# Order of three transposing DMAs on one queue: z of batch 2 between the two planes of h

**Profiler page.** One profiled execution on the slowest core, in us unless ns is written; L12 is line 12 of the kernel. 1 busy time (PEld: TensorE's weight loads), 2 busy tenths in 40 slices (PEclk: granted clock), 3 DMA queues, 4 the chain that ended last, 5 costly groups with the idle time before them and its releaser, 6 DMA issues.

```text
span 194.6 us, 4286 instructions
## 1 busy us (share of the span) xinstructions
PE 185.7 (95%) x1394; PEld 162.2 (83%) x1394; DVE 134.6 (69%) x472; ACT 123.7 (64%) x265; POOL 42.8 (22%) x64
## 2 busy tenths in 40 slices
PE   7799999998999999899999999999999999999991
PEld 2699999995569989789989899899899899677651
DVE  1465555555886199878787887988956607688893
ACT  3554544434777777668769588476685679399440
POOL 2000000001322375272481562422020200020000
PEclk9999999999999999999999999999999999999999
DMA  5573433000000432509345134004003000013436
GB/s 140 118 180 53 92 70 68 0 0 2 0 2 3 82 80 67 100 3 99 64 30 105 34 71 91 2 0 81 0 16 68 0 3 0 0 60 100 158 113 203
DMA packets 34216, 11.46 MB, mean 59 GB/s; under 512 B 27128, under 2 KB 34136, under 8 KB 34200
## 3 DMA queue, kind: packets, MB, share of 16 engines
q1 hardware_dynamic: 33510, 10.61, 25.4%
q10 hardware_dynamic: 690, 0.65, 1.0%
HBM read 3.48 MB, written 3.06 MB: 34 GB/s over the span
## 4 chain that ended last, share of the span: by engine, by line
PE 82%; DVE 9%; ACT 3%; issue 2%; DMA 1%; SPq 1%; POOL 0%; DVEq 0%; ACTq 0%
PE bank L632 28%; PE bank L483 16%; PE bank L612 6%; PE bank L666 5%; PE bank L593 4%; PE bank L594 4%; PE bank L592 4%; PE bank L431 3%; PE bank L653 3%; PE bank L654 2%; DMA zt<-z_split 1%; PE bank L570 1%; PE bank L448 1%; PE bank L452 1%; PE bank L725 1%
## 5 line engine op out<-in xcount | busy, mean ns | idle before, releaser
L632 PE MATMUL bank<-z,e 128*128 128x129 f32 (+3 forms) x576 | 71.5, 274 | 0.0
L632 PEld LDWEIGHTS bank<-z,e 128*128 128x128 f32 (+3 forms) x576 | 68.2, 187 | 0.4
L853 ACT ACTIVATE e<-bank,shift_c 128x746 f32<-128x746 f32 (+5 forms) x48 | 29.6, 620 | 24.9 <-PE bank L594 14.5
L797 ACT ACTIVATE y<-bank,bias_c 128x373 f32 (+1 forms) x16 | 9.2, 572 | 18.5 <-PE bank L483 18.5
L862 ACT ACTIVATE e<-bank 128x640 f32<-128x640 f32 (+4 forms) x40 | 19.2, 481 | 2.4 <-PE bank L612 2.2
L593 PE MATMUL bank<-zt 128*128 128x373 f16 (+2 forms) x72 | 20.6, 286 | 0.1
L594 PE MATMUL bank<-zt 128*128 128x373 f16 (+2 forms) x72 | 20.6, 286 | 0.0
L925 ACT ACTIVATE g<-bank,fc_bias 128x374 f32<-128x374 f32 x32 | 15.7, 579 | 7.4 <-PE bank L654 7.3
L592 PE MATMUL bank<-zt 128*128 128x373 f16 (+2 forms) x70 | 19.5, 286 | 0.9 <-DMA zt<-z_split 0.9
L612 PE MATMUL bank<-ident,e 128*128 128x128 f32 (+3 forms) x120 | 20.1, 276 | 0.2 <-ACT e L853 0.2
L877 ACT ACTIVATE n<-h,ln_off,ln_rstd 128x128 f32<-128x128 f32 x48 | 20.0, 487 | 0.0
(11 more groups left out here) (152 smaller groups left out, 332.8 us busy)
## 6 DMA issues: line engine op xcount, KB each, us to landing
out<-r SPq DMA_DIRECT2D x7, 256.0 KB
xin<-in_x SPq DMA_DIRECT2D x8, 160.0 KB
out<-r SPq DMA_DIRECT2D x7, 117.0 KB
xin<-in_x SPq DMA_DIRECT2D x8, 74.4 KB
xin<-in_x SPq DMA_DIRECT2D x16, 32.0 KB
fc_rows<-in_L_ffn_fc_w SPq DMA_DIRECT2D x1, 256.0 KB, 3.0
out<-r ACTq DMA_DIRECT2D x1, 256.0 KB
xin<-in_x SPq DMA_DIRECT2D x8, 29.2 KB
```

Source lines behind the costliest of these rows:

```text
L632: last = nc.tensor.matmul(o_ps[0:cols, par, j * (C + 1):(j + 1) * (C + 1)], e[0:rows, k, tile_cols(i):tile_cols(i) + cols], z[zu][0:rows, ...
L853: nc.scalar.activation(e[:, i, tile_cols(i):T], s_flat[i % 2][:, upper(i)], ACT.Exp, bias=shift_c[:, :]).then_inc(e_ok, 1)
```

**Starting point.**

| | before |
|---|---|
| time, median of 3 runs | 197.34 us (197.1 to 197.7) |
| the profiled execution: its own time | 196.38 us |
| its span in the trace | 194.6 us |
| TensorE busy | 185.7 us, 95% |
| VectorE busy | 134.6 us, 69% |
| ScalarE busy | 123.7 us, 64% |
| GpSimd busy | 42.8 us, 22% |
| chain that ended last | TensorE 82%, VectorE 9%, ScalarE 3%, DMA 1%, SP queue 1% |
| granted TensorE clock | 0.998 |

**Reference program.**

```python
h = _L0_tok_ref(x, W, b, gamma, beta)        # (8, 746, 128), mean and variance over all batches
z = _layernorm(h, axis=-1)
h = h + softmax(z @ z.T) @ z                 # per batch, float32
h = h + _L0_ffn_ref(_layernorm(h, axis=-1))  # Haar step, 64 -> 128 -> 512 -> 64, inverse Haar step
...
```

**Patch.** For batch 2 the SP queue issues plane 0 of h, then both parities of z, then plane 1 of h. All other batches keep their order.

```diff
+            def transpose_half(k, half):
+                sp.wait_ge(h_halves_ok, 2 * k - 1 + half)
+                if k > 1:
+                    sp.wait_ge(h_merged, k - 1)
+                sp.dma_start_transpose(ht_halves[:, half, :, :], h_halves[:, half, :]).then_inc(ht_in, 16)
+
             def transpose_halves(k):
                 for half in range(2):
-                    sp.wait_ge(h_halves_ok, 2 * k - 1 + half)
-                    if k > 1:
-                        sp.wait_ge(h_merged, k - 1)
-                    sp.dma_start_transpose(ht_halves[:, half, :, :], h_halves[:, half, :]).then_inc(ht_in, 16)
+                    transpose_half(k, half)
 
             transpose_z(1)
             transpose_halves(1)
             for b in range(2, B):
-                if b <= B - 3:
+                if b == 2:
+                    transpose_half(b, 0)
+                elif b <= B - 3:
                     transpose_halves(b)
                 transpose_z(b)
+                if b == 2:
+                    transpose_half(b, 1)
```

**Estimate beforehand.** The prediction took TensorE to bound the attention stage, fed without a gap except a 0.93 us wait at batch 2. Its sum was 197.34 - 0.62 = 196.7 us; predicted 196.75 us, range 196.35 to 197.3.

**Effect.** New time over old: 0.9953, so close to no change.

| | before | after |
|---|---|---|
| time, median of 22 runs each | 196.57 us | 195.75 us |
| ratio of the times, 95% interval | | 0.9953 (0.9937 to 0.9969) |
| the profiled execution: its own time | 196.38 us | 195.66 us |
| its span in the trace | 194.6 us | 193.8 us |
| TensorE busy | 185.7 us, 95% | 185.6 us, 96% |

The kernel became 0.47% faster, 0.92 us with an interval of 0.61 to 1.24 us. (One of the 22 runs of the changed kernel took 1067 us; it is left out of the ratio, and without it the median is 195.66 us.) The kernel before had a median of 197.34 us in its first three runs and 196.57 us in the 22 of this comparison.

A forecast was written before the change was run, and what follows sets the result against it.

The forecast's parts named there:

- the mechanism: Start of batch 2: TensorE's wait for z falls from 0.93 to about 0.26 us, starting 0.6 to 0.67 us earlier.
- When z goes out: SP queue, batch 2: z transposes, released by the split itself, start near 77.0, 0.6 us earlier, landing about 81.15.
- What plane 1 costs when it is late: Batch 2: plane 1 issued about 79.55 instead of 76.21, landed by 82.45, before GpSimd needs it at 82.68.
- the path to slower: Late plane 1 delays GpSimd and later planes, holding batch 3's z a further microsecond: about 197.9 us; slower by over 0.3%: 0.07.
- Whether the gain lasts: Batch 3: at most 0.4 us slack; split expected to move with TensorE, otherwise some 0.3 us given back.
- the first term of the sum: Whole kernel: the time before the change, 197.34 us, from which the saving was subtracted.
- within 0.3%: Whole kernel: outcome with a time within 0.3% of the kernel before, chance 0.50.
- faster by over 0.3%: Whole kernel: outcome with a time more than 0.3% below the kernel before, chance 0.43.
- The second term, the saving: Start of batch 2: TensorE's shorter wait for z takes 0.62 us off the kernel's time.

The follow-up runs named there:

- second comparison: The changed kernel, unaltered, timed again against the kernel before: 195.41 us, ratio 0.9942 (0.992 to 0.9964).

**Why the mechanism held and the time lay below the range.**

**The main cause, shown.** TensorE stood idle at the start of batch 2 until z had landed. Moving plane 1 of h behind z cut that wait from 0.93 to 0.32 us (0.33 in a second trace), and every later stage and the end moved forward with it, by 0.61 us in the traces. The times say somewhat more, 0.92 us (0.61 to 1.24). With plane 1 put between the two parities of z, TensorE waited 1.64 us and the kernel took 197.06 us against 195.41 us of the changed one in the same group. So it is what stands ahead of the last parity of z that counts.

**When z goes out.** The prediction had it near 77.0, landing at 81.15, with a wait of 0.26 us left. Corrected for the 0.20 us by which this execution ran ahead before the change, it was 77.03, 81.17 and 0.32 us. Right. But the prediction saw only plane 1's issue in z's way (76.21 to 77.51). In front of it stood a pause of the queue, 0.44 us after plane 0's issue, that nothing in the program asks for. Without it z could have gone out near 77.15 in the old order too, so by this estimate some 0.45 of the 0.58 us by which z is earlier come from taking the pause out of z's way, and 0.1 to 0.15 us from plane 1's issue beyond it.

**What plane 1 costs when it is late.** The prediction had it issued at 79.55 and landed by 82.45, in time for GpSimd at 82.68. It was issued at 79.47, landed 2.5 us later, near 82.0, and GpSimd's wait stayed at 1.83 us. The margin was 0.5 us instead of 0.23, because planes land faster than z (2.5 instead of 2.9 us). With both planes behind z the margin was gone: plane 1 landed at 84.04, GpSimd started at 84.19 instead of 82.49, z of batch 3 stood behind its planes, and the kernel took 196.54 us, 1.1 us more than with plane 1 alone moved. That is the path to slower that the prediction named. How much of the 1.1 us it makes isn't shown: in that trace TensorE's extra waits are 0.28 us from the pause, now between the parities of z, and 0.18 us at the start of batch 3, and those 0.18 needed one issue of 2.07 instead of 1.2 us as well.

**Whether the gain lasts.** The prediction made it hang on the split of batch 3 moving with TensorE. It moved: z of batch 3 went out at 90.01 instead of 90.82. And z gains nothing where nobody waits for it: with the new order in batches 2 to 5 the kernel took 195.83 us, not less than the 195.41 and 195.66 us of the changed kernel.

**The step that failed: the first term of the sum, 197.34 us.** It was the median of three runs (197.1 to 197.7). Over 22 runs the same kernel has 196.57 us, 0.77 us less, and its profiled execution took 196.38 us. Of all 92 runs of this kernel 26 lie above 197 us, so three such runs in a row were an unlucky draw, or had a cause that no run here shows. From 196.57 the predicted saving of 0.62 us gives 195.95 us, 0.2 us above the measured 195.75; the range of 196.35 to 197.3 us was narrow around a level that was less certain than the saving. Of the three outcomes "within 0.3%" had the highest chance, 0.50, and "faster by over 0.3%", which came about with 0.47%, 0.43.

**The second term, the saving, was small by a third.** 0.62 us were forecast, the traces show 0.61, and the times say 0.92 (0.61 to 1.24), in a second comparison 1.14 us (0.7 to 1.6). A part of the difference can be explained. In 2 of 8 traces plane 0's issue took 2.2 instead of 1.2 us. In the old order, with the pause removed, TensorE then waited 1.50 us; in the new order, where plane 0 has 1.3 us before z's split is ready, a wait of 0.53 us. So in such executions the change is worth some 0.8 us more: an estimate, 1.50 less the 0.45 to 0.5 us expected without the long issue makes 1.0, and less 0.21 in the new order. If 2 in 8 is the rate, that adds 0.2 us on average, 0.8 in all, inside both intervals. It would also make the kernel before scatter more, and it does: 26 of its 92 runs lay above 197 us, and none of 33 of the changed one. That this is the excess isn't shown: the rate rests on two cases, neither of them in the unaltered kernel before, a second trace of that kernel had a normal issue, and none of its slowest runs (198.3 to 199.8 us) was traced.

**The pause.** It follows one place in SP's program, not one operation: it came after plane 0 in the order of before and with the new order in batches 2 to 5, between the parities of z when z was issued ahead of both planes, and vanished from in front of plane 1 when two instructions were added ahead. In the changed kernel it falls between plane 0 (ended at 75.49) and the split of z (ready near 76.75), and costs nothing.

**What to carry to other kernels.**

On an in-order queue, put the transfer that an engine stands waiting for ahead of one that is needed later, and check how long the displaced one may be late: with one plane moved behind z there was 0.5 us to spare, with both there was none. Read the queue's own gaps too: by the estimate above, most of what this change gained in the trace was a pause of 0.44 us, not the issue of the plane. Free time in front of the critical issue can be worth more than one trace shows, because it also takes up a long issue that only some executions have. And a forecast of an absolute time is no better than its base: here the saving was read from rows to 0.1 us, but the median of three runs that it was taken from was 0.8 us too high.

**What the runs showed of the hardware that was not expected.**

- **A pause at a place in the program.** The SP queue paused for 0.44 us after the instruction that issues its fifth transpose in both traces of the kernel before, in the run with z ahead of both planes and in the one with the new order in batches 2 to 5 (otherwise 0.05 us between issues, or 0.1 with one wait between). Two instructions put ahead removed it there. An instruction packet of 8 KB on queue 14 marks the place in the packet records: in all eight traces it starts 1.06 to 1.11 us after the end of the queue's 112th recorded instruction (in the kernel before at 76.78, after 75.69). With the two instructions added, the 112th is the fourth transpose, ended at 68.67, and the packet starts at 69.75: it moved with the place, into a stretch in which the queue was waiting anyway. The Trainium skill, "Runtime: NRT & Kernel Launch", section "Instruction fetch mechanics", says that instructions are refilled in blocks and that crossing a block's boundary is mostly hidden. A pause that is fixed in the program agrees with such a boundary; that it is one wasn't shown, and in the four traces where the queue had work ready behind it, it was not hidden.
- **Long issues.** Of the 192 transposing issues in the eight traces 13 took more than 1.35 us, up to 2.24 us. By the packet records each of the 13 overlapped with an instruction packet of 16 KB on queue 8, which take 0.9 to 1.6 us (the 2.20 us issue at 74.31: a packet from 74.69 to 76.03). In the kernel before such a packet ended at 74.58, just as plane 0's issue began at 74.48, and the issue took 1.21 us. Another 15 issues overlapped with one and were not long, so the packet is a condition at most. Which engine the packet serves is not shown, nor is it that the packet causes the long issue.
